# FP4 codes of two consecutive weight units decoded by one set of operations

**Profile.** The page is one execution under the profiler, slowest core; times in us unless marked ns, Lnnn a source line. Parts: engine busy times, 40 slices in busy tenths (PEclk is TensorE's granted clock), DMA queues, the critical chain, the costliest instruction groups (busy, mean ns, idle before and its releaser), DMA issues.

```text
span 393.7 us, 5530 instructions; the slowest of 8 cores (389.6 to 393.7 us)
## 1 busy us (share of the span) xinstructions
PE 350.4 (89%) x2007; PEld 201.4 (51%) x2007; DVE 343.1 (87%) x670; ACT 183.1 (47%) x282; POOL 56.4 (14%) x29
## 2 busy tenths in 40 slices
PE   6999856976898699999999999999999999896980
PEld 2476556926875376444444444444444444464740
DVE  1598999999958789899999999999999999996377
ACT  3595944421333345654454446545544555454220
POOL 2242988882000000000000000000000000000000
PEclk9979869889699999999999999999999999998996
DMA  7950000231122023242233333331423233310002
GB/s 192 251 199 2 1 2 0 82 106 53 55 64 71 1 79 109 75 139 87 74 111 105 108 107 106 110 107 57 125 92 104 107 107 108 107 27 2 0 2 107
DMA packets 17546, 32.86 MB, mean 83 GB/s; under 512 B 1904, under 2 KB 2288, under 8 KB 17392
## 3 DMA queue, kind: packets, MB, share of 16 engines
q1 hardware_dynamic: 17520, 32.52, 26.3%
HBM read 31.46 MB, written 1.05 MB: 83 GB/s over the span
## 4 chain that ended last, share of the span: by engine, by line
PE 62%; DVE 28%; issue 5%; ACT 4%; DMA 1%; DVEq 0%; SPq 0%; ACTq 0%
PE bank L871 36%; PE bank L881 16%; PE bank L784 3%; DVE zone_a L302 3%; PE bank L840 2%; DVE weights L699 2%; DVE misc L587 2%; DVE zone_d L316 2%; PE bank L796 1%; DMA zone_a<-wqkv 1%; DVE zone_a L710 1%; DVE misc L618 1%; DVE fp_bits L687 1%; DVE fp_sign L685 1%; DVE zone_c L743 1%
## 5 line engine op out<-in xcount | busy, mean ns | idle before, releaser
L871 PE MATMUL bank<-x_transposed,zone_a 128*128 128x512 f16 (+1 forms) x384 | 66.7, 332 | 5.5 <-DVE zone_c L747 5.4
L871 PE MATMUL bank<-x_transposed,weights 128*128 128x256 f16 (+1 forms) x384 | 65.0, 326 | 5.3 <-DVE zone_c L747 3.5
L486 ACT ACTIVATE zone_d<-zone_c 128x512 f16<-128x512 f32 (+1 forms) x40 | 21.8, 545 | 83.4 <-DVE zone_c L747 83.4
L699 DVE SCALAR_TENSOR_TENSOR weights<-fp_bits,scale_ring 128x1024 f32<-128x1024 fp8e5 x48 | 58.4, 1218 | 0.2
L871 PEld LDWEIGHTS bank<-x_transposed,zone_a 128*128 128x128 f16 x384 | 38.2, 100 | 33.6 <-DVE zone_a L710 4.3
L871 PEld LDWEIGHTS bank<-x_transposed,weights 128*128 128x128 f16 x384 | 37.2, 98 | 32.6 <-issue 6.9
L871 PE MATMUL bank<-x_transposed,zone_b 128*128 128x512 f16 x192 | 42.7, 379 | 0.0
L736 DVE SCALAR_TENSOR_TENSOR zone_c<-zone_c,bank 128x512 f32<-128x512 f32 (+1 forms) x40 | 23.1, 578 | 12.8 <-ACT zone_c L473 12.7
L881 PE MATMUL bank<-zone_a,zone_d 128*128 128x512 f16 x144 | 33.5, 379 | 0.8 <-DVE zone_d L716 0.8
L881 PE MATMUL bank<-weights,zone_d 128*128 128x512 f16 x144 | 33.7, 379 | 0.0
L871 PEld LDWEIGHTS bank<-x_transposed,zone_b 128*128 128x128 f16 x192 | 18.8, 98 | 22.7
(11 more groups left out here) (100 smaller groups left out, 522.7 us busy)
## 6 DMA issues: line engine op xcount, KB each, us to landing
code_ring<-codes SPq DMA_DIRECT2D x48, 256.0 KB, 3.0
scale_ring<-scales SPq DMA_DIRECT2D x48, 256.0 KB, 2.7
zone_a<-wqkv SPq DMA_DIRECT2D x8, 256.0 KB, 8.6
zone_a<-xblk SPq DMA_DIRECT2D x4, 256.0 KB, 6.9
rows<-wo SPq DMA_DIRECT2D x1, 1024.0 KB, 13.4
rows<-x_rows SPq DMA_DIRECT2D x1, 1024.0 KB, 6.8
out<-rows SPq DMA_DIRECT2D x4, 256.0 KB, 2.2
rotary_table<-table SPq DMA_DIRECT2D x1, 512.0 KB, 9.4
```

What stands on the lines that cost most here:

```text
L486: nc.scalar.activation(inter[:, nt, 0, lo:hi], inter32[:, t % 2, lo:hi], ACT.Copy).then_inc(inter_hi, 1)
L699: nc.vector.scalar_tensor_tensor(by_nibble(two(W32, u, UW)), by_nibble(two(BITS, u, UW).bitcast(F8)), FP4_BITS * FFN_SCALE, two(SCL, u, UC ...
L871: last = nc.tensor.matmul(ps[:, lo:hi], hidden_weight(c, m, kt, a, nt), xt[:, h, kt, lo:hi], start=(kt == 0 and a + h == 0), stop=(kt == K ...
```

**Old kernel.**

| what | value |
| --- | --- |
| median of 3 runs (lowest to highest) | 396.68 us (395.14 to 398.71) |
| profiled execution: its time; span of its slowest core | 395.53 us; 393.7 us |
| busy: TensorE, VectorE, ScalarE, GpSimd | 350.4, 343.1, 183.1, 56.4 us |
| 160 to 200 us of the span: TensorE, VectorE, ScalarE busy | 40.00, 38.19, 20.19 us |
| 320 to 360 us: TensorE, VectorE, ScalarE busy | 34.46, 36.77, 19.78 us |
| TensorE's waits for VectorE's L747 from 320 us on | 5.4 us, 2 times |
| `narrow` (L453), mean of 48 | 618 ns |
| one load of codes, 256 KB, from issue to landing (median) | 3.0 us |

**Reference program.**

```python
low = W_packed & 15; high = W_packed >> 4 & 15
vals = NVFP4_LUT[stack([low, high])] * scales        # Wg, Wu: [4096, 512], Wd: [512, 4096]
gate = xt @ Wg.T; up = xt @ Wu.T
inter = gelu_tanh(gate) * up
out = inter @ Wd.T
x = layernorm(x + attention(x)); x = layernorm(x + ffn(x))
```

**Modification.**

`decode` does nothing for an odd unit. For an even unit it waits for the bytes of both units of the pair, runs each of its five operations over both buffers (twice the elements, the shifts with two runs of 256 elements at each partition), and reports on a new semaphore, `decoded`. `rescale` waits for that one. `narrow` waits for the decode of the pair before in place of a rescale, and in the loop of turns ScalarE narrows both units of a pair in the turn that has the even one. The sign buffer doubles. In the orders of the prologue the two narrows of a pair stand together.

```diff
-        SIGN = sb("fp4_sign", UW, U8)
+        SIGN = sb("fp4_sign", 2 * UW, U8)
             def narrow(u):
                 act.wait_ge(codes_loaded[u % 2], 16 * (u // 2 + 1))
-                ge(act, w32_ready, u - 1)
+                ge(act, decoded, u // 2)
...
                 for u in units:
-                    narrow(u)
+                    if u % 2 == 0:
+                        narrow(u)
+                        narrow(u + 1)
                 gate_square(t)
...
             def decode(u):
-                dve.wait_ge(c8_ready, u + 1)
-                ge(dve, w32_ready, u - 1)
-                pairs = two(C8, u, UC).bitcast(U16)
-                bits, sign = two(BITS, u, UW).bitcast(U16), SIGN[:, :].bitcast(U16)
-                low, high = slice(0, UC // 2), slice(UC // 2, UC)
-                own_dq.tick(nc.vector.tensor_scalar(bits[:, low], pairs, 1, 0x0E0E,
+                if u % 2:
+                    return
+                dve.wait_ge(c8_ready, u + 2)
+                ge(dve, w32_ready, u)
+                pairs = C8[:, :].bitcast(U16).rearrange("p (u n) -> p u n", u=2)
+                bits, sign = [v[:, :].bitcast(U16).rearrange("p (u c n) -> p u c n", u=2, c=2) for v in (BITS, SIGN)]
+                own_dq.tick(nc.vector.tensor_scalar(bits[:, :, 0, :], pairs, 1, 0x0E0E,
                                                     ALU.logical_shift_left, ALU.bitwise_and))
...
                 own_dq.wait()
-                own_dq.tick(nc.vector.tensor_tensor(bits, bits, sign, ALU.bitwise_or))
+                nc.vector.tensor_tensor(BITS[:, :].bitcast(U16), BITS[:, :].bitcast(U16), SIGN[:, :].bitcast(U16),
+                                        ALU.bitwise_or).then_inc(decoded, 1)
             def rescale(u):
-                own_dq.wait()
+                dve.wait_ge(decoded, u // 2 + 1)
...
-                 ("rescore", 5), ("turned_high", 1), ("rescore", 6), ("rescore", 7), ("whi", 0), ("narrow", 2),
-                 ("whi", 1), ("narrow", 3), ("keep_high", 0), ("keep_high", 1), ("turned_high", 2), ("whi", 2),
-                 ("narrow", 4), ("turned_high", 3), ("whi", 3), ("narrow", 5), ("whi", 4)])
+                 ("rescore", 5), ("turned_high", 1), ("rescore", 6), ("rescore", 7), ("narrow", 2), ("narrow", 3),
+                 ("whi", 0), ("whi", 1), ("keep_high", 0), ("keep_high", 1), ("narrow", 4), ("narrow", 5),
+                 ("turned_high", 2), ("whi", 2), ("turned_high", 3), ("whi", 3), ("whi", 4)])
```

More of the change, by code:

```diff
@@ L271, in build @@
         x1_hi, x1_lo = sem("x1_hi"), sem("x1_lo")
-        c8_ready, w32_ready = sem("c8_ready"), sem("w32_ready")
+        c8_ready, decoded, w32_ready = sem("c8_ready"), sem("pair_decoded"), sem("w32_ready")
         weight_hi, weight_lo = sem("weight_hi"), sem("weight_lo")
@@ L676, in decode @@
             def decode(u):
-                dve.wait_ge(c8_ready, u + 1)
-                ge(dve, w32_ready, u - 1)
-                pairs = two(C8, u, UC).bitcast(U16)
-                bits, sign = two(BITS, u, UW).bitcast(U16), SIGN[:, :].bitcast(U16)
-                low, high = slice(0, UC // 2), slice(UC // 2, UC)
-                own_dq.tick(nc.vector.tensor_scalar(bits[:, low], pairs, 1, 0x0E0E,
+                if u % 2:
[5 more added lines that the diff above has]
+                own_dq.tick(nc.vector.tensor_scalar(bits[:, :, 0, :], pairs, 1, 0x0E0E,
                                                     ALU.logical_shift_left, ALU.bitwise_and))
-                own_dq.tick(nc.vector.tensor_scalar(sign[:, low], pairs, 4, 0x8080,
+                own_dq.tick(nc.vector.tensor_scalar(sign[:, :, 0, :], pairs, 4, 0x8080,
                                                     ALU.logical_shift_left, ALU.bitwise_and))
-                own_dq.tick(nc.vector.tensor_scalar(bits[:, high], pairs, 3, 0x0E0E,
+                own_dq.tick(nc.vector.tensor_scalar(bits[:, :, 1, :], pairs, 3, 0x0E0E,
                                                     ALU.logical_shift_right, ALU.bitwise_and))
-                own_dq.tick(nc.vector.tensor_scalar(sign[:, high], pairs, 0, 0x8080,
+                own_dq.tick(nc.vector.tensor_scalar(sign[:, :, 1, :], pairs, 0, 0x8080,
                                                     ALU.logical_shift_right, ALU.bitwise_and))
                 own_dq.wait()
-                own_dq.tick(nc.vector.tensor_tensor(bits, bits, sign, ALU.bitwise_or))
+                nc.vector.tensor_tensor(BITS[:, :].bitcast(U16), BITS[:, :].bitcast(U16), SIGN[:, :].bitcast(U16),
+                                        ALU.bitwise_or).then_inc(decoded, 1)
             def rescale(u):
-                own_dq.wait()
+                dve.wait_ge(decoded, u // 2 + 1)
                 dve.wait_ge(scales_loaded[u % 2], 16 * (u // 2 + 1))
```

**Forecast.** VectorE and ScalarE were taken to pace the code units. Six four-turn periods cost 29 us, less 5 from the prologue and half a microsecond at the end: +23.5, forecast 420 us, 8 times in 10 between 405 and 430.

**Effect.** The edit cost 8.0% of the run time.

The changed kernel takes 428.46 us (median of 4 runs, 427.29 to 429.39) against 396.10 us before: ratio 1.080, 95% interval 1.076 to 1.084. It is 32 us slower. The profiled execution took 427.55 us, its slowest core, core 4, spans 425.8 us.

What follows compares the result with a forecast made beforehand.

Steps and rivals of the forecast that it cites:

- VectorE and ScalarE set the pace of the units, and TensorE needs about 31 us for four turns: Steady turns before the change: VectorE idles only waiting for ScalarE, 0.64 us once in two turns; TensorE needs about 31 us.
- The merge saves about 0.5 us a pair: Decode on VectorE: one decode takes 1.0 us, about 0.07 us fixed cost per shift; a merged pair saves about 0.5 us.
- Behind a turn that makes one unit the next turn comes 3.9 us later, behind one that makes two 1.3: L736, turn's first operation: late odd codes delay it 3.3 us, 3.9 with decode, behind one-unit turns; 1.3 behind two-unit turns.
- Four turns lose 4.8 us, six groups 29: Turns 8 to 31: four turns last about 36 us instead of 31.2, TensorE waits; six such periods cost 29 us.
- The prologue gains 5 us: Prologue: unit 1's decode beside GpSimd, 85.25 to 91.56 us, leaves the chain; unit 0's grows little; about 5 us earlier.
- The last turns gain half a microsecond: End of the kernel: half a microsecond is taken off the sum.
- The other way that the prediction named: Odd codes land before ScalarE wants them, VectorE gets under TensorE's pace: about 387 us; faster by over 1% had chance 0.10.
- the 5.4 us that TensorE waits late: TensorE's late waits before the change: 5.4 us, to vanish with the prologue's 5 if odd codes land in time.

**Why the prediction was right.**

The main cause of the 32 us: with the pairing ScalarE must narrow the odd unit's codes in the same turn as the even one's, in front of the gate square, and SyncE issues those codes only behind the even unit's scales, which wait for a rescale just done. ScalarE stands still for the load, and VectorE and then TensorE with it: VectorE's wait at the first operation of a turn grew from 8.4 to 40.1 us over turns 8 to 31. With nothing changed but the order of the loads, codes ahead of scales in each pair, the changed kernel fell from 428.46 to 392.91 us; ScalarE's wait for codes of 43.8 us nearly went, and four turns of the steady part went from 36.73 to 31.21 us.

The steps of the prediction, one by one:

- *VectorE and ScalarE set the pace of the units, and TensorE needs about 31 us for four turns.* Held, by a hair. Before the change VectorE started four turns every 31.18 us, and TensorE, without a wait, every 31.07 (the products of one turn start at 213.68 us, those of the fourth after it at 244.75). So there was next to nothing to gain, and a wait added to VectorE's work soon showed: TensorE's waits for VectorE's intermediates in turns 8 to 31 went from 1.6 us, once, to 27.1 us, 15 times.
- *The merge saves about 0.5 us a pair.* Held: 1.54 us for a pair against 2.0 for two single decodes. With the merge alone undone the changed kernel took 436.21 us, 7.8 us more.
- *Behind a turn that makes one unit the next turn comes 3.9 us later, behind one that makes two 1.3.* Held as the least that was seen: the first interval went from 6.52 to between 10.27 and 12.30 us (3.8 to 5.8 more), the second from 9.07 to between 10.30 and 11.74 (1.2 to 2.7 more).
- *Four turns lose 4.8 us, six groups 29.* Too small: 5.6 and 33.5. The sum used the 3.0 us that the median load takes to land. In turns 8 to 31 the loads of codes took 2.8 us at the least, 3.0 in the median and 4.9 at the most, and a load on the chain passes each late landing on to the turn, while an early one can give back only 0.2. From issue to narrowing the twelve loads that ScalarE waited for took 3.6 us on the average, which over two loads is 1.1 us more in four turns; the two other turns gained 0.7 us together, a little more than was forecast. Why these loads came late was not tested. The six groups lasted from 35.55 to 37.77 us; the shortest are the 36 that were forecast.
- *The prologue gains 5 us, since the decode of unit 1, slow beside GpSimd, goes.* Too large: 2.4 us came by the start of turn 0, and 1.7 by turn 8. Two things were not counted. The rescale and the low half that moved up to the place of that decode were slow there too, 2.93 us each in place of 1.22, so that its 6.3 us bought only 2.4 on every core. And the same stall came in again: ScalarE waited 5.30 us for the codes of unit 5, with a step of the attention behind it. From the addition of the attention's result to turn 0 the cores took 27.9 to 28.7 us before, 28.6 to 30.8 with the change, and 25.4 to 27.0 with codes ahead of scales, where turn 0 started 4.9 us earlier than before.
- *The last turns gain half a microsecond.* They lost 0.4, which is within what two executions differ by.

The mechanism was the one forecast, and its size was too low: the time grew by 32.4 us where the sum had 23.5. Both misses have one sign, so the time of 428.46 us lies only 1.5 us inside the upper end of the range.

The other way that the prediction named, odd codes that land in time, is the kernel with the loads reordered. For it the prediction had 387 us: the prologue's 5 us gone, and with them the 5.4 us that TensorE waits late. It took 392.91 us. Turn 8 started 4.2 us earlier than before, but the late waits stayed: from 320 us on TensorE waited 5.9 us for VectorE's intermediates. The steady turns had nothing to give: a group of four without a late load lasted 31.03 us, 0.15 less than before, and TensorE itself needs 31.07. Four cores had such groups throughout; on the slowest core late loads brought the mean to 31.21. With the same early loads and a pair decoded by ten operations of the old length a group lasts 32.44 us, so the pairing costs 1.26 us in four turns and the merge gives 1.41 back, 0.47 for each of three pairs. What the profile shows of that cost is VectorE's wait in front of the low half: none in these turns before, 7.8 us in the changed kernel and as much with the loads reordered, which is 1.3 us in four turns, for a single decode had filled that time. That this is all of the cost was not tested, nor whether the odd unit narrowed behind the gate square would do as well as the reordered loads.

**What to carry to other kernels.**

Where two steps are made into one, the merged step needs its later input as early as its first one; follow each input back to the instruction that issues its load, and see what that queue makes the load stand behind. A queue that keeps its order turns a wait meant for one load into a wait for all that come after, here 35.6 us of 428.46: loads go in the order in which they are needed. And a term that lies on the chain many times over is priced by the spread of its duration, not by the median alone.

**What the runs showed of the hardware.**

Shifts on VectorE that follow each other start 0.135 us apart with 256 elements at each partition and 0.20 apart with 512, while one is shown as 0.22 and 0.28 us. So, as an estimate from the first two figures, 256 elements more cost 0.07 us, and another 0.07 is fixed.

Two loads of codes issued right after each other landed later than single ones: 3.0, 4.1 and 5.4 us (least, median, most) with the loads reordered, 2.8, 3.0 and 4.9 in the changed kernel. On the eight cores the medians are 3.2 to 4.2 against 3.0 to 3.1. It cost little: ScalarE waited for them at most twice a core in turns 8 to 31, 1.1 us at the most.

Beside GpSimd's products in the prologue, a shift of 0.22 us took 1.93, and in the changed kernel the rescale and the low half that moved into that place took 2.93 us each, 1.22 elsewhere; all eight reductions took about 1.21 us each, whether GpSimd worked beside them or not. The Trainium skill (SBUF — State Buffer, "Who interferes with whom") says that VectorE's operations with two inputs in SBUF contend with a GpSimd operation that reads SBUF, that `tensor_scalar` can contend in its two-port modes, and that on trn2 `tensor_reduce` never does. This trace agrees: the operations that were held are of the first two kinds. Taking one of them away brought the next ones to its place, and they were held too: of the decode's 6.3 us, 2.4 were gained.
